# A two-layer graph network on one core: the variance guard and the minus-mean factor on GpSimd, ScalarE's output rows in two halves

### Which function is being tuned?

```python
def _layernorm(x, eps=1e-05):
    return (x - mean(x)) / sqrt(var(x) + eps)

h  = relu(x @ Ws0 + mean_neigh(x) @ Wn0 + b0)
x1 = _layernorm(x + h @ Ws1 + mean_neigh(h) @ Wn1 + b1)
# attention layer; a node without edges has agg = 0
out    = agg + (x1 @ Wskip + bskip)                 # 512 wide
normed = (out - mean(out)) * rsqrt(var(out) + eps) * ln_g + ln_b
result = _layernorm(x1 + elu(normed @ Wlin + blin + x1))
```

### Which lines change?

GpSimd instead of VectorE takes the maximum with zero (b_var) and makes minus the mean times the reciprocal deviation (b_nm3), the latter in two steps through a new tile b_nmean. ScalarE writes two blocks of output rows, copies x1T, computes h1, and then writes the other two. The waits follow.

```diff
@@ -160,7 +160,7 @@
         b_st = carve(48)
         b_mv = carve(24)
         b_ln, b_rs = carve(12), carve(12)
-        b_nm3 = carve(4)
+        b_nm3, b_nmean = carve(4), carve(4)
         b_small_end = carve_at[0]
 
         carve_at[0] = 0
@@ -688,6 +688,10 @@
 
         brs1, brs2, brs3 = (b_rs[:, 4 * k:4 * k + 4] for k in range(3))
 
+        def rows_out(act, u, r):
+            return act.activation(b_o[u % 2][:, r * D:(r + 1) * D], b_w[u % 2][:, r * D:(r + 1) * D],
+                                  ACT.Identity, scale=brs3[:, r:r + 1], bias=b_nm3[:, r:r + 1])
+
         def b_act(act):
             credit(act, "b_xT b_x1T b_h1 b_x1 b_o b_e b_ln b_rs")
             with act.Fori(0, TILES // 4) as i:
@@ -704,10 +708,8 @@
 
                     act.wait_ge(step("b_nm3"), made(B_LAG, "b_nm3", it, 6))
                     act.wait_ge(dma_st[(u - 2) % 4], landed(i + (1 if u >= 2 else 0)))
-                    for r in range(R):
-                        t = act.activation(b_o[u % 2][:, r * D:(r + 1) * D], b_w[u % 2][:, r * D:(r + 1) * D],
-                                           ACT.Identity, scale=brs3[:, r:r + 1], bias=b_nm3[:, r:r + 1])
-                    t.then_inc(step("b_o"), 1)
+                    for r in range(R // 2):
+                        rows_out(act, u, r)
 
                     act.wait_ge(step("b_px1T"), made(B_LAG, "b_px1T", it, 2))
                     act.wait_ge(step("b_pmg"), freed(B_LAG, "b_pmg", it, 2, 1))
@@ -717,6 +719,11 @@
                     act.wait_ge(step("b_py"), freed(B_LAG, "b_py", it, 0, 1))
                     act.activation(b_h1T, PH[:], ACT.Relu, bias=b0x[:, 0:1]).then_inc(step("b_h1"), 1)
 
+                    for r in range(R // 2, R):
+                        t = rows_out(act, u, r)
+                    t.then_inc(step("b_o"), 1)
+
+                    act.wait_ge(step("b_var"), made(B_LAG, "b_var", it, 3))
                     act.wait_ge(step("b_bn2"), made(B_LAG, "b_bn2", it, 5))
                     act.wait_ge(step("b_bn1"), made(B_LAG, "b_bn1", it, 1))
                     act.activation(b_ln, mv(b_mv)[:, :, 1], ACT.Ln, bias=eps[:, 0:1]).then_inc(step("b_ln"), 1)
@@ -734,7 +741,7 @@
                     t.then_inc(step("b_x1"), 1)
 
         def b_dve(v):
-            credit(v, "b_z b_bn1 b_bn2 b_nm3 b_var b_vs b_s1 b_s2 b_t b_w")
+            credit(v, "b_z b_bn1 b_bn2 b_vs b_s1 b_s2 b_t b_w")
             with v.Fori(0, TILES // 4) as i:
                 for u in range(4):
                     it = 4 * i + u
@@ -753,14 +760,12 @@
                         t = v.bn_stats(b_st[:, 6 * r:6 * r + 6], b_w[(u - 5) % 2][:, r * D:(r + 1) * D])
                     t.then_inc(step("b_s2"), 1)
 
-                    v.wait_ge(step("b_vs"), turn_end(it))
-                    v.tensor_scalar(mv(b_mv)[:, 4:8, 1], mv(b_mv)[:, 4:8, 1], 0.0, None, ALU.max).then_inc(step("b_var"), 1)
-
                     v.wait_ge(step("b_py"), made(B_LAG, "b_py", it, 1))
                     for r in range(R):
                         t = v.bn_stats(b_st[:, 24 + 6 * r:30 + 6 * r], PY[(u - 1) % 2][:, r * D:(r + 1) * D])
                     t.then_inc(step("b_s1"), 1)
                     wait_apart(v, step("b_s2"), turn_end(it))
+                    wait_apart(v, step("b_nm3"), turn_end(it, 1))
                     for r in range(R):
                         t = v.bn_aggr(b_mv[:, 16 + 2 * r:18 + 2 * r], b_st[:, 6 * r:6 * r + 6])
                     t.then_inc(step("b_bn2"), 1)
@@ -786,12 +791,8 @@
                                                    op0=ALU.mult, op1=ALU.add)
                     t.then_inc(step("b_z"), 1)
 
-                    v.wait_ge(step("b_o"), freed(B_LAG, "b_o", it, 5, 1))
-                    v.scalar_tensor_tensor(out=b_nm3, in0=mv(b_mv)[:, 8:12, 0], scalar=-1.0, in1=brs3,
-                                           op0=ALU.mult, op1=ALU.mult).then_inc(step("b_nm3"), 1)
-
         def b_pool(g):
-            credit(g, "b_x1c")
+            credit(g, "b_x1c b_var b_nm3")
             for s in range(2, 4):
                 gather_src(g, s)
             g.wait_ge(s_red, 16)
@@ -804,6 +805,20 @@
                                 b_x1[(u - 2) % 4].rearrange("p (r d) -> p r d", r=R),
                                 cl[:].rearrange("p (a d) -> p a d", a=1).to_broadcast([P, R, D]),
                                 ALU.add).then_inc(step("b_x1c"), 1)
+
+            def not_below_zero(it):
+
+                g.wait_ge(step("b_vs"), turn_end(it))
+                g.tensor_scalar(mv(b_mv)[:, 4:8, 1], mv(b_mv)[:, 4:8, 1], 0.0, None, ALU.max).then_inc(step("b_var"), 1)
+
+            def minus_mean(it):
+
+                g.wait_ge(step("b_bn2"), turn_end(it))
+                g.tensor_scalar(b_nmean, mv(b_mv)[:, 8:12, 0], -1.0, None, ALU.mult).then_inc(step("b_nmean"), 1)
+                g.wait_ge(step("b_nmean"), it + 1)
+                g.wait_ge(step("b_rs"), turn_end(it))
+                g.wait_ge(step("b_o"), freed(B_LAG, "b_o", it, 5, 1))
+                g.tensor_tensor(b_nm3, b_nmean, brs3, ALU.mult).then_inc(step("b_nm3"), 1)
 
             def node_row(t):
 
@@ -828,6 +843,7 @@
                     g.dma_start(dst_row[:, at:at + part], dst[at:at + part].rearrange("(a n) -> a n", a=1)
                                 .to_broadcast([P, part])).then_inc(s_row, 16)
                 x1c(it, it % 4)
+                not_below_zero(it)
                 if it <= NT:
                     node_row(it)
                 for t in range(2 * it, 2 * it + 2):
@@ -843,6 +859,7 @@
                         g.indirect_dma_start(out=look[:, 0, e:e + 1], out_offset=None, in_=redirect,
                                              in_offset=bass.IndirectOffsetOnAxis(ap=idx[:, SRC, e:e + 1], axis=0),
                                              bounds_check=N - 1, oob_is_err=False).then_inc(dma_k[e % 4], 16)
+                minus_mean(it)
             g.wait_ge(s_row, 16 * (TILES // 8 + (1 if spread < E else 0)))
             for k in range(4):
                 g.wait_ge(dma_k[k], 16 * len(range(k, NT, 4)))
```

### Where does the old version spend its time?

How to read it: one execution, slowest core, us unless ns; L and a number is a source line. 1 busy time by engine, 2 the same in 40 slices (tenths; PEclk the granted TensorE clock), 3 DMA queues, 4 the chain that set the end, 5 groups by cost and what they waited for, 6 DMA issues and landing times. The chain is left out here.

```text
span 1797.8 us, 33483 instructions
## 1 busy us (share of the span) xinstructions
PE 1541.1 (86%) x7741; PEld 1073.8 (60%) x7741; DVE 1262.8 (70%) x6041; ACT 1123.2 (62%) x3049; POOL 1041.2 (58%) x1038
## 2 busy tenths in 40 slices
PE   3599999999999998995554799999999999999892
PEld 2477777777777777884554355555555555555451
DVE  4899999999999995553775455556555655565552
ACT  0499999999999993441444155556555655565562
POOL 4688888778888755653773644444444444454220
PEclk9799999999999999997666999999999999999995
DMA  2366666644444432331221211111111111111000
GB/s 77 106 157 157 157 153 160 157 147 145 145 149 144 144 131 72 94 86 29 59 65 53 66 33 34 34 36 35 36 34 37 36 33 34 36 37 34 12 12 4
DMA packets 124689, 142.48 MB, mean 79 GB/s; under 512 B 32658, under 2 KB 75629, under 8 KB 124578
## 3 DMA queue, kind: packets, MB, share of 16 engines
q1 hardware_dynamic: 97378, 105.01, 19.4%
q0 software_dynamic: 27200, 36.26, 8.9%
HBM read 75.35 MB, written 74.38 MB: 83 GB/s over the span
## 5 line engine op out<-in xcount | busy, mean ns | idle before, releaser
L1227 POOL DMA_INDIRECT out_dram<-big,idx x98 | 98.8, 1008 | 365.2 <-ACT big L1396 270.4
L1210 POOL DMA_INDIRECT big<-x_tab,look x196 | 197.5, 1007 | 89.9 <-issue 57.7
L683 PE MATMUL pb<-MG_s,big 128*128 128x256 f32 x832 | 208.2, 393 | 38.7 <-ACT big L714 38.7
L683 PEld LDWEIGHTS pb<-MG_s,big 128*128 128x128 f32 x832 | 149.9, 190 | 140.8 <-ACT big L714 124.6
L1532 DVE CUSTOM_DVE_ANT_0 big<-pb,big,zero 128x128 f32<-128x128 f32 x392 | 114.1, 347 | 101.9 <-PE pb L1300 101.0
L708 ACT ACTIVATE big<-big 128x128 f32<-128x128 f32 x416 | 170.0, 481 | 1.2 <-DVE big L790 1.1
L665 PE MATMUL pb<-C_s,big 128*128 128x128 f32 x832 | 162.1, 277 | 0.0
L666 PE MATMUL pb<-Ws1c_s,big 128*128 128x128 f32 x832 | 162.0, 277 | 0.0
L803 POOL TENSOR_TENSOR big<-big,cl 128x512 f32<-128x512 f32 x104 | 133.2, 1281 | 48.3 <-ACT big L732 45.2
L1401 ACT ACTIVATE big<-big,eps 128x1 f32<-128x1 f32 x98 | 28.9, 294 | 199.3 <-DVE big L1542 199.3
L317 POOL DMA_INDIRECT a_xs<-in_x_dram,idx x98 | 99.0, 1010 | 79.0 <-issue 45.6
(11 more groups left out here) (339 smaller groups left out, 4048.3 us busy)
## 6 DMA issues: line engine op xcount, KB each, us to landing
big<-in_x_dram SPq DMA_DIRECT2D x104, 256.0 KB, 3.3
x_tab<-big SPq DMA_DIRECT2D x98, 256.0 KB
out_dram<-big SPq DMA_DIRECT2D x98, 256.0 KB, 2.2
h1e_tab<-a_rows SPq DMA_DIRECT2D x25, 256.0 KB, 2.4
x_tab<-a_rows SPq DMA_DIRECT2D x25, 256.0 KB, 2.3
big<-in_edge_attr_dram SPq DMA_DIRECT2D x97, 64.0 KB
big<-x_tab,look POOLq DMA_INDIRECT x196, 2.6
dst_row<-in_dst_dram POOLq DMA_DIRECT2D x13, 240.2 KB, 6.0
```

What stands on the lines that cost most here:

```text
L683: t = pe.matmul(o, b_x1T[:, r * P:(r + 1) * P], MG_s[:], start=True, stop=True)
L1210: g.indirect_dma_start(out=o, out_offset=None, in_=x1_tab, in_offset=bass.IndirectOffsetOnAxis(ap=look[:, a, j:j + 1], axis=0), bounds_che ...
```

### How fast was the old version?

| what | value |
|---|---|
| time, median of 3 (range) | 1799.34 us (1797.13 to 1799.82) |
| profiled execution: its time, its span | 1799.62 us, 1797.8 us |
| busy over the span: TensorE, VectorE, ScalarE, GpSimd | 1541.1, 1262.8, 1123.2, 1041.2 us |
| busy within 300 to 600 us, the middle of the node stage | 282.7, 293.7, 278.1, 236.5 us |
| granted TensorE clock in that stretch | 1.00 |

### Did it help?

The edit cost 2.9% of the run time.

The changed kernel takes 1852.33 us (median of 8 runs, 1848.41 to 1855.78) against 1799.41 us, a ratio of 1.0291 (95% interval 1.0278 to 1.0305). Its profiled execution has a span of 1848.8 us, 51.0 us more than before.

What follows compares the result with a forecast made beforehand. GpSimd was taken to bound the node stage: three small operations, 68 us over 104 turns, against 48 us of slack give 20 us more, so 1799 plus 20 is 1819 us; range 1796 to 1843 us.

Steps and rivals of the forecast that it cites:

- GpSimd becomes the limit: Node stage: GpSimd, with 0.46 us a turn to spare, becomes the bound and ScalarE waits for the factor; 20 us more.
- The price of the three operations: GpSimd, node stage: the guard and the factor's two steps cost about 0.65 us a turn, 68 us over 104 turns.
- 1.5 us as a length that might be spared: GpSimd's DMA issue takes 1.0 instead of 1.5 us; with cheaper small operations, 1785 us; chance of faster 0.15.
- All spare time counted as usable: GpSimd's wait before its addition of x1c, 48.3 us in 104 turns, was all subtracted from the operations' 68 us.
- the ring of ScalarE's output rows, copy of x1T, TensorE and copy of xT: Closes the node stage's 5.83 us turn; moving two output rows out wins at most 0.15 us a turn, some 15 us.
- The later end of the output rows adds nothing: VectorE's sum of b_w waits for the later output rows, adding nothing if GpSimd is the bound.

### Why the direction was right and the size was not

The cause of the measured 53 us: three small operations, the guard and the two steps of the factor, were added to GpSimd's list, and GpSimd had less room than they take. With them alone the kernel took 1863.5 us against 1799.9; with ScalarE's new order alone it took 1789.9; with the guard alone put back on VectorE it took 1818.8 against 1852.3; and with one of GpSimd's three DMAs moved out of the turns the loss in the turn was gone (5.72 us against 6.39, and 5.92 before the change).

**GpSimd becomes the limit.** Forecast: it has 0.46 us a turn to spare, gets more than that, and ScalarE waits for the factor ahead of its output rows. Right: the spare wait fell from 48.3 to 5.6 us, and ScalarE waited 66.6 us in all for the factor. In a steady turn GpSimd waits for no other engine over 6.30 us.

**The price of the three operations.** This is the step that failed: "0.15, 0.15 and 0.2 us, 0.1 us between the factor's two dependent steps, and 0.05 us of issue: about 0.65 us a turn". The guard and the factor's two steps measured 0.338, 0.266 and 0.199 us in the mean. The bookkeeping of the two traces closes: GpSimd's busy time rose by 1114.9 - 1041.2 = 73.7 us (the rows of the three add up to 83.6 us, but some overlap their neighbours a little), new idle time before the factor's steps was 6.3 + 13.8 = 20.1 us, and 48.3 - 5.6 = 42.7 us of spare time was used up. 73.7 + 20.1 - 42.7 = 51.1 us; the span grew by 51.0. The forecast had 52 us for the operations and 16 for the idle time between them, 68 in all, less 48 us of spare time: 20. So 22 of the missing 31 us lie in the operations themselves. The addition of 4 elements was priced well, from rows of additions (0.20 forecast, 0.199). The two operations with a constant were put below it, nearer to a fill of one element (0.098 us), with no row of their kind that small on GpSimd and below the 0.169 us that the same guard took on VectorE. The factor's first step took 0.26 us in the median and never under 0.225, and the guard 0.22 us where nothing was in its way.

**The guard's other 0.12 us.** The guard took 0.22 us in most turns. It took 0.66 to 0.68 us in the 27 of 104 turns in which it started while VectorE ran the ELU's operation on b_t, which has two inputs in SBUF; in all other turns it took at most 0.34 us. A DMA's issue on GpSimd had two such lengths, 1.0 and 1.5 us, already before the change. The forecast saw 1.5 us as a length that might be spared and did not see that a new operation in the list may be stretched too; nothing was spared, as the issues took 332.9 us in all before and 332.2 after. The strongest evidence is the pair of runs with the factor one place earlier: b_t's operation took 2.04 us with both inputs in SBUF and 0.65 us with one in PSUM, and the kernel 1924.7 and 1883.7 us. The Trainium skill, page "SBUF — State Buffer", section "Who interferes with whom", says that a VectorE instruction with two SBUF inputs contends with a GpSimd instruction that reads SBUF, and that one with at most one SBUF input does not, outside VectorE's two-port modes. These two runs agree, with 2.04 against 0.65 us.

**How much of the loss is such stretch.** With the small operations alone, 26 of the 84 turns with three indirect DMAs and no plain one took 5.83 to 5.85 us, with nothing in GpSimd's list stretched, and 34 took 6.70 to 6.83 us. Unstretched, the longer list therefore just fits the 5.83 us that a turn took before. The 6.30 us of the changed kernel's steady turn are that list with two DMA issues lengthened, by 0.37 and 0.09 us. The kernel before had such a lengthened issue too (1.5 us), but had room for it.

**All spare time counted as usable.** 5.6 of the 48.3 us stayed idle, nearly all of it in five turns in which GpSimd issues fewer DMAs, two in the middle of the stage and three at its end. A small miss.

**What the new order is worth.** Forecast: the ring of ScalarE's output rows, copy of x1T, TensorE and copy of xT shortens, for 15 us at most. Measured alone, with the guard and the factor still on VectorE: 10 us less. It then ran into VectorE, busy for 294.25 of 300 us. With the small operations on GpSimd and one DMA moved out of the turns, the turn was 0.20 us shorter than before the change, 20 us in 104 turns, a little more than the forecast's most. Beside the small operations the order was worth 11 us (1863.5 against 1852.3), although GpSimd was the limit in both; the forecast had nothing for that. Most of it, 8.5 us, is the guard's group, which fell from 43.7 to 35.2 us: with the new order 27 guards instead of 45 started inside b_t's operation, and each of the 18 is some 0.44 us shorter.

**The later end of the output rows adds nothing.** Right: VectorE waited 71.5 us for it, and the order that causes this wait is the faster one, alone and together with the rest.

### What carries over to other kernels?

An engine with idle time is not free. GpSimd was idle for 63.5 of 300 us in the node stage, but only its wait for others counts as room, and here that was 0.46 us of a 5.9 us turn. Price a tiny operation by a row of its own kind and engine; a fill is not a model for arithmetic. Where VectorE and GpSimd both work on SBUF, count beside each GpSimd operation that may fall on a VectorE operation with two SBUF inputs a stretched length too, and expect a reordering to move the collision.

### What did the hardware show that was not expected?

Moving the factor's two operations, 0.45 us, by one place in GpSimd's list lengthened every turn by 0.7 us (7.10 against 6.39), with GpSimd waiting for no other engine in a steady turn of either. By the mean lengths of its groups, 0.32 us is the guard (0.654 against 0.338), 0.14 us the DMA issue behind it (1.452 against 1.314), 0.06 us the addition (1.330 against 1.266) and 0.2 us more issue time ahead of the DMA that follows the factor (0.50 against 0.30).

An indirect DMA's issue on GpSimd took about 1.0 us, and up to 1.5 us when it began inside a VectorE operation of 512 elements with two SBUF inputs. The kernel before shows both; GpSimd's and VectorE's timelines:

```profile
403.19 1.01 POOL L843 DMA_INDIRECT look<-redirect,idx  x1 [0.30 <-issue]
404.50 1.51 POOL L843 DMA_INDIRECT look<-redirect,idx  x1 [0.30 <-issue]
```
```profile
403.68 0.66 DVE L773 SCALAR_TENSOR_TENSOR big<-big 128x512 f32<-128x512 f32 x1
404.44 0.69 DVE L777 TENSOR_TENSOR big<-big 128x512 f32<-128x512 f32 x1
```

The first issue began before b_t's operation, overlapped it only later and stayed at 1.01 us; the second began inside b_w's. Of the 296 issues of the node stage 94 began inside such an operation, and each of these ended 0.84 to 0.93 us after that operation did, so the less of it was left, the less the issue was lengthened. Of the 77 issues longer than 1.2 us, 76 are among these 94; in the changed kernel it is all 69. Which part of the issue is held up was not tried.
